# Head weights loaded third, seven products of zeros in TensorE's early gaps, and new instruction orders on all engines

### Which function is being tuned?

```python
h = jnp.maximum(_layernorm(x, axis=-1), 0.0)      # x (64, 128, 256), adj (64, 128, 128)
x = x + L0(h)   # per head (8 x 32): Xp = h Wp + bp; Xc = Xp C^T
                # attn = tanh(adj * (Xc Xp^T)); relu(attn Xp)
h = jnp.maximum(_layernorm(x, axis=-1), 0.0)
x = x + L1(h)   # L = (adj + I) scaled by degree^-0.5 on both sides; L (h W + b)
h = jnp.maximum(_layernorm(x, axis=-1), 0.0)
x = x + L2(h)   # Wh = h W; leaky_relu(Wh a1 + (Wh a2)^T), masked by adj > 0.5,
                # softmax(axis=1), times Wh, elu
h = jnp.maximum(_layernorm(x, axis=-1), 0.0)
x = x + L3(h)   # three times adj (x W) + b, relu after the first two
return x
```

### What does the change do?

The head weights' load moves ahead of stream 1's x. Four steps with 2, 1, 2 and 2 products of zeros go into TensorE's order, between the first steps of stream 0 and the transposes of streams 1 and 2; they write a part of `score_ps` that nothing reads before the scores overwrite it. All numbers of `START` are new, so that neighbouring steps change places on every engine. The branches for products with whole f32 weights in `gcn` and `wh` are added, but all four streams stay on the cut weights, so no such product is done.

```diff
 START = dict(
+    keep_warm=(5.89, 7.58, 9.43, 11.59),
     heads_hi=(7.41,),
-    heads_lo=(9.66,),
+    heads_lo=(11.1,),
...
-    stats0=(3.15, 4.4, 6.47, 6.8, 8.1, 8.8, 12.03, 11.1),
+    stats0=(3.14, 3.66, 7.14, 6.81, 8.09, 8.42, 9.89, 13.14),
...
-    normalise0=(4.74, 6.17, 9.36, 8.5, 10.49, 10.79, 15.26, 14.96),
+    normalise0=(4.71, 5.63, 10.21, 8.86, 10.51, 10.81, 15.37, 16.59),
...
-    transpose0g=(5.2, 6.63),
-    relu0g=(5.71, 7.14),
-    project0g=(7.1, 8.24),
-    project_out=(9.42, 16.03, 16.74, 24.3),
-    transform=(10.35, 16.97, 17.84, 25.84),
+    transpose0g=(5.18, 6.65),
+    relu0g=(5.88, 7.13),
+    project0g=(6.82, 8.24),
+    project_out=(9.42, 15.7, 17.35, 24.43),
+    transform=(10.29, 16.8, 18.23, 25.81),
...
-    scores=(12.07, 18.7, 23.7, 27.65),
+    scores=(12.46, 18.77, 23.49, 27.63),
...
-    transpose0=(None, 9.82, 11.26, 16.53),
+    transpose0=(None, 10.83, 11.92, 17.35),
...
-    project=(None, 13.65, 15.09, 22.25),
+    project=(None, 13.97, 15.38, 21.1),
...
-    load_heads=(3,),
+    load_heads=(1,),
...
+    KEEP_WARM = (2, 1, 2, 2)
...
+            def keep_warm(i):
+
+                for _ in range(KEEP_WARM[i]):
+                    mm(score_ps[:, 2, 0:P], zeros[:], zeros[:])
...
             def gcn(q):
...
+                s = q // PAIR
+                if s in GCN_HALVES:
+                    pe.wait_ge(s_w_lo["gcn"], 1)
+                    pe.wait_ge(s_hT_lo[1], nth("relu1_lo", q))
+                    last = by_nodes(bank_of(q)[:, 0:D], q, Wg_r, hT_r[s])
+                else:
+                    pe.wait_ge(s_w_gcn, 16)
+                    pe.wait_ge(s_hT_hi[1], nth("relu1", q))
+                    last = by_nodes_whole(bank_of(q)[:, 0:D], q, Wg_sb, hT[s])
+                last.then_inc(s_gcn_ps, 1)
```

More of the change, by code:

```diff
@@ L6 @@
 START = dict(
+    keep_warm=(5.89, 7.58, 9.43, 11.59),
     heads_hi=(7.41,),
-    heads_lo=(9.66,),
[L9 to L20, removed]
-    stats0=(3.15, 4.4, 6.47, 6.8, 8.1, 8.8, 12.03, 11.1),
-    variance0=(3.6, 5.04, 7.13, 7.25, 9.13, 9.25, 12.49, 12.6),
@@ L23 @@
-    scale0=(3.82, 5.25),
-    normalise0=(4.74, 6.17, 9.36, 8.5, 10.49, 10.79, 15.26, 14.96),
-    scale0p=(None, 7.47, 9.47, 13.6),
-    transpose0g=(5.2, 6.63),
-    relu0g=(5.71, 7.14),
-    project0g=(7.1, 8.24),
-    project_out=(9.42, 16.03, 16.74, 24.3),
-    transform=(10.35, 16.97, 17.84, 25.84),
-    transform_out=(11.42, 18.04, 19.46, 27.0),
-    to_nodes=(13.12, 20.84, 21.38, 28.69),
-    nodes_out=(13.85, 22.4, 22.88, 29.81),
-    scores=(12.07, 18.7, 23.7, 27.65),
-    mask_scores0=(13.31, 21.91, 24.93, 30.54),
@@ L36 @@
[L36 to L47, removed]
@@ L48 @@
-    transpose0=(None, 9.82, 11.26, 16.53),
-    relu0=(None, 10.55, 11.98, 17.46),
-    relu0_lo=(None, 11.43, 12.71, 18.8),
-    project=(None, 13.65, 15.09, 22.25),
[L52 to L102, removed]
+    heads_lo=(11.1,),
+    gcn_hi=(14.76,),
+    gcn_lo=(19.66,),
+    att_cols=(18.35,),
+    att_hi=(20.56,),
+    att_lo=(26.82,),
+    conv1_w_hi=(21.07,),
+    conv1_w_lo=(25.45,),
+    conv2_w_hi=(36.54,),
@@ new lines @@
+    conv2_w_lo=(42.83,),
+    conv3_w_hi=(25.54,),
+    conv3_w_lo=(29.67,),
+    bias_less_one=(30.9,),
+    stats0=(3.14, 3.66, 7.14, 6.81, 8.09, 8.42, 9.89, 13.14),
+    variance0=(3.6, 4.12, 7.59, 7.46, 8.74, 9.16, 13.47, 13.6),
+    scale0=(3.86, 4.77),
+    normalise0=(4.71, 5.63, 10.21, 8.86, 10.51, 10.81, 15.37, 16.59),
+    scale0p=(None, 7.85, 9.42, 13.86),
+    transpose0g=(5.18, 6.65),
+    relu0g=(5.88, 7.13),
+    project0g=(6.82, 8.24),
+    project_out=(9.42, 15.7, 17.35, 24.43),
@@ new lines @@
+    transform=(10.29, 16.8, 18.23, 25.81),
+    transform_out=(11.46, 18.06, 20.08, 26.98),
+    to_nodes=(13.44, 23.05, 27.11, 28.56),
+    nodes_out=(14.28, 23.96, 29.35, 29.83),
+    scores=(12.46, 18.77, 23.49, 27.63),
+    mask_scores0=(14.24, 20.44, 24.83, 30.56),
+    tanh0=(16.41, 22.06, 28.4, 31.81),
+    mask_scores1=(16.89, 21.57, 25.96, 29.01),
+    tanh1=(19.14, 23.01, 27.46, 30.3),
+    attend=(20.24, 24.61, 30.0, 32.92),
+    attend_out=(21.59, 26.06, 31.25, 34.74),
+    back=(22.61, 26.71, 32.0, 35.61),
@@ new lines @@
+    residual0=(23.77, 23.43, 28.16, 27.49, 32.81, 33.86, 36.43, 36.77),
+    degrees=(11.72, 18.02, 15.87, 22.7),
+    lap_a=(15.61, 18.51, 22.9, 23.83),
+    adj_mask=(16.39, 34.53, 15.67, 16.19),
+    lap_b=(21.07, 17.23, 16.54, 14.92),
+    lap_c=(22.33, 21.76, 29.09, 24.88),
+    transpose0=(None, 10.83, 11.92, 17.35),
+    relu0=(None, 11.94, 12.77, 18.54),
+    relu0_lo=(None, 12.57, 13.67, 19.77),
+    project=(None, 13.97, 15.38, 21.1),
+    normalise1=(24.37, 24.11, 28.76, 28.5, 33.27, 34.73, 38.4, 37.44),
@@ new lines @@
+    square1=(25.14, 33.28, 33.68, 35.88, 34.34, 37.33, 38.78, 37.81),
+    scale1=(28.19, 33.87, 34.77, 37.53, 35.84, 38.54, 40.55, 44.16),
+    transpose1=(25.49, 32.43, 31.07, 31.83, 36.15, 35.38, 44.74, 39.36),
+    relu1=(26.54, 33.02, 32.76, 35.22, 37.07, 36.28, 45.69, 39.89),
+    relu1_lo=(27.83, 33.53, 34.2, 35.69, 38.07, 37.11, 46.27, 41.63),
+    gcn=(29.09, 34.0, 34.67, 37.83, 38.54, 40.18, 47.88, 43.13),
+    gcn_out=(30.18, 35.31, 36.02, 38.92, 39.68, 43.47, 50.09, 45.03),
+    laplacian=(30.86, 36.05, 36.7, 39.53, 40.88, 44.62, 50.92, 46.09),
@@ new lines @@
+    residual1=(31.77, 37.69, 39.31, 40.34, 41.96, 45.89, 51.75, 47.15),
+    normalise2=(32.28, 38.66, 40.72, 40.98, 42.47, 46.68, 52.53, 48.46),
+    square2=(35.48, 39.18, 42.34, 41.36, 44.47, 54.18, 53.0, 49.62),
+    scale2=(36.74, 39.76, 46.54, 42.04, 45.07, 54.87, 54.01, 50.57),
+    transpose2=(32.69, 39.64, 41.55, 41.38, 42.88, 49.22, 52.95, 48.86),
+    relu2=(34.08, 40.77, 42.08, 42.74, 43.64, 51.81, 53.65, 49.36),
+    relu2_lo=(34.99, 41.31, 42.73, 43.15, 44.18, 54.46, 54.14, 49.77),
@@ new lines @@
+    wh=(36.8, 41.78, 47.21, 43.94, 45.28, 55.35, 54.65, 50.24),
+    wh_out=(38.21, 43.0, 48.2, 44.93, 46.62, 56.78, 55.67, 52.37),
+    spread=(39.24, 43.82, 48.73, 45.98, 47.16, 57.83, 56.2, 52.9),
+    z_out=(39.64, 44.22, 49.11, 46.38, 47.91, 59.2, 56.54, 53.4),
+    logits=(40.07, 44.83, 49.51, 46.94, 49.25, 59.6, 57.0, 53.93),
+    exp=(40.39, 45.31, 50.28, 47.53, 51.16, 60.07, 57.42, 54.57),
+    reciprocal=(41.24, 45.82, 50.8, 48.04, 51.68, 60.59, 57.94, 55.43),
+    normalise_probs=(41.56, 46.06, 51.36, 48.53, 51.92, 61.14, 58.17, 55.66),
@@ new lines @@
+    product=(42.47, 46.51, 51.81, 49.12, 52.37, 61.78, 58.96, 56.25),
+    elu_exp=(43.37, 47.26, 52.74, 50.02, 53.91, 62.92, 59.81, 57.16),
+    elu_relu=(43.86, 47.68, 53.16, 50.48, 54.78, 63.41, 60.23, 57.58),
+    residual2=(44.5, 48.13, 53.61, 50.93, 57.2, 63.86, 60.68, 58.33),
+    stats3=(45.42, 48.71, 55.1, 51.36, 58.01, 64.8, 61.11, 58.89),
+    variance3=(46.6, 49.17, 55.56, 52.46, 58.78, 65.45, 61.57, 59.81),
+    scale3=(47.41, 49.43, 56.15, 52.71, 59.03, 65.7, 61.82, 60.08),
+    normalise3=(48.62, 50.67, 57.81, 56.04, 61.71, 67.19, 63.59, 61.22),
@@ new lines @@
+    residual2_bias=(69.5, 66.76, 68.13, 67.44, 71.1, 68.82, 70.19, 72.24),
+    ah=(49.77, 51.32, 58.62, 56.7, 62.55, 68.54, 64.5, 61.9),
+    ah_out=(51.54, 52.1, 59.45, 58.3, 66.22, 69.39, 65.25, 64.08),
+    ah_lo=(52.13, 52.79, 59.89, 59.21, 66.64, 69.81, 65.67, 65.13),
+    conv1=(53.26, 60.36, 70.28, 66.35),
+    conv1_out=(54.96, 62.2, 71.39, 67.68),
+    conv1_hi=(55.82, 63.07, 72.61, None),
+    conv1_lo=(56.38, 64.18, 73.29, None),
+    support2=(57.95, 57.13, 64.94, 65.64, 74.77, 74.07, 71.79, 69.19),
@@ new lines @@
+    support2_out=(58.94, 58.56, 65.96, 66.67, 75.88, 75.09, 75.35, 72.46),
+    conv2=(59.38, 67.77, 76.9, 75.79),
+    conv2_out=(60.46, 68.52, 77.97, 76.67),
+    conv2_hi=(61.65, 70.13, 79.25, None),
+    conv2_lo=(62.11, 70.59, 79.71, None),
+    support3=(62.98, 63.79, 72.34, 73.36, 81.39, 80.46, 78.21, 79.07),
+    support3_out=(66.93, 65.52, 73.67, 75.62, 82.42, 81.71, 79.7, 80.57),
+    conv3=(75.48, 68.97, 77.99, 76.69, 82.85, 82.22, 80.14, 82.1),
+    residual3=(77.95, 73.91, 78.91, 77.61, 83.78, 83.35, 81.07, 82.92),
@@ L103 @@
+    store=(177.95, 173.91, 178.91, 177.61, 183.78, 183.35, 181.07, 182.92),
     load_x=(0, 2, 3.5, 5),
-    load_heads=(3,),
+    load_heads=(1,),
     load_transform=(4,),
@@ L143, in build @@
     LAST = STREAMS - 1
+    GCN_HALVES = (0, 1, 2, 3)
+    ATT_HALVES = (0, 1, 2, 3)
     SUPPORT2_HALVES = (0, 1, 2)
     SUPPORT3_HALVES = (0, 1, 2)
+    in_halves = {1: GCN_HALVES, 2: ATT_HALVES}
     WARM_UPS = 11
+    KEEP_WARM = (2, 1, 2, 2)
     EPS = 1e-5
@@ L468, in step @@
                 def step(q):
+                    s = q // PAIR
+                    to = hT_r[s][0] if s in in_halves[l] else hT[s]
                     act.wait_ge(s_hT_ps[l], nth(f"transpose{l}", q))
-                    nc.scalar.activation(chunks_of(hT_r[q // PAIR][0], q), bank_chunks(q),
-                                         ACT.Relu).then_inc(s_hT_hi[l], 1)
+                    nc.scalar.activation(chunks_of(to, q), bank_chunks(q), ACT.Relu).then_inc(s_hT_hi[l], 1)
```

(29 more changed lines are left out.)

### Where does the old version spend its time?

How to read it: one execution, slowest core, us unless ns; L and a number is a source line. 1 busy time by engine, 2 the same in 40 slices (tenths; PEclk the granted TensorE clock), 3 DMA queues, 4 the chain that set the end, 5 groups by cost and what they waited for, 6 DMA issues and landing times.

```text
span 95.8 us, 2259 instructions; the slowest of 8 cores (92.7 to 95.8 us)
## 1 busy us (share of the span) xinstructions
PE 86.2 (90%) x778; PEld 76.4 (80%) x778; DVE 71.5 (75%) x208; ACT 65.7 (69%) x177; POOL 52.6 (55%) x122
## 2 busy tenths in 40 slices
PE   5965988999977798969999999899999999999980
PEld 5954967978965685758998898697998999999960
DVE  0255886996999999999999899897899715411640
ACT  6014064999966999948898798998997467338330
POOL 3232543040976999577688868586979894000000
PEclk9999589999999999999999999999999999999999
DMA  2989989910000000000000000000000101010114
GB/s 57 154 178 316 276 213 262 312 47 0 10 0 0 3 0 7 0 3 0 0 7 0 0 0 0 0 3 7 0 0 0 52 3 62 3 48 6 55 55 164
DMA packets 6155, 5.52 MB, mean 58 GB/s; under 512 B 640, under 2 KB 5376, under 8 KB 6144
## 3 DMA queue, kind: packets, MB, share of 16 engines
q1 hardware_dynamic: 6144, 5.38, 21.0%
HBM read 4.33 MB, written 1.05 MB: 56 GB/s over the span
## 4 chain that ended last, share of the span: by engine, by line
PE 43%; DVE 18%; ACT 13%; POOL 10%; DMA 7%; issue 5%; SPq 1%; DVEq 0%; POOLq 0%; ACTq 0%
PE bank L758 24%; PE score_ps L758 16%; DMA Wp_sb<-w_heads 7%; POOL rstd L386 5%; DVE scores_sb L661 4%; DVE xn L632 3%; DVE mask L652 3%; ACT u L542 2%; POOL rstd L383 2%; DVE x_res L671 2%; ACT wh L523 2%; ACT squared L478 1%; DVE x_out L740 1%; POOL rstd L397 1%; ACT xn L485 1%
## 5 line engine op out<-in xcount | busy, mean ns | idle before, releaser
L661 DVE TENSOR_TENSOR scores_sb<-score_ps,adjT 128x1024 f32<-128x1024 f32 x8 | 9.6, 1214 | 0.9 <-PE score_ps L758 0.9
L386 POOL TENSOR_TENSOR rstd<-rstd,minus_half 128x1 f32<-128x1 f32 x16 | 9.4, 589 | 1.3
L512 ACT ACTIVATE scores_sb<-scores_sb 128x1024 f32<-128x1024 f32 x8 | 8.3, 1056 | 1.2 <-DVE scores_sb L661 1.1
L478 ACT ACTIVATE squared<-xn 128x256 f32<-128x256 f32 x16 | 6.6, 415 | 2.6 <-DVE xn L632 2.6
L599 DVE BATCH_NORM_STATS2 stats<-x_in 128x6 f32<-128x256 f32 x8 | 3.3, 422 | 5.5 <-DMA x_in<-x 5.5
L632 DVE TENSOR_SCALAR xn<-x_res,sums 128x256 f32<-128x256 f32 x16 | 6.7, 422 | 0.1
L359 POOL TENSOR_TENSOR W_r_lo<-W_sb,W_r_hi 128x512 fp32r<-128x512 f32 x3 | 3.9, 1305 | 4.8 <-ACT W_r_hi L455 4.8
L485 ACT ACTIVATE xn<-x_res,shift,rstd 128x256 f32<-128x256 f32 x8 | 4.8, 599 | 1.6 <-POOL shift L400 1.6
L758 PE MATMUL score_ps<-zeros 128*128 128x128 f32 x22 | 5.0, 424 | 1.0 <-POOL zeros L345 1.0
L562 ACT ACTIVATE u<-score_ps 128x256 f32<-128x256 f32 x8 | 3.0, 380 | 4.0 <-PE score_ps L758 4.0
L438 POOL TENSOR_TENSOR x_res<-x_res,b_sb 128x256 f32<-128x256 f32 x8 | 5.7, 746 | 0.1
(11 more groups left out here) (181 smaller groups left out, 342.1 us busy)
## 6 DMA issues: line engine op xcount, KB each, us to landing
out_x<-x_out SPq DMA_DIRECT2D x8, 128.0 KB, 1.8
x_in<-x SPq DMA_DIRECT2D x3, 256.0 KB, 6.4
W_sb<-w_conv SPq DMA_DIRECT2D x3, 256.0 KB, 7.0
adjT<-adj_t SPq DMA_DIRECT2D x4, 128.0 KB, 6.2
adj_in<-adj SPq DMA_DIRECT2D x4, 128.0 KB, 5.2
x_in<-x SPq DMA_DIRECT2D x2, 128.0 KB, 3.1
Wp_sb<-w_heads SPq DMA_DIRECT2D x1, 256.0 KB, 6.5
Wg_sb<-w_gcn SPq DMA_DIRECT2D x1, 256.0 KB, 5.0
```

The costliest lines, as they stand in the source:

```text
L386: nc.gpsimd.tensor_tensor(inv_std, inv_std, minus_half[:, 0:1], ALU.pow).then_inc(s_rstd[l], 1)
L478: nc.scalar.activation(squared[s][:, g, :], xn[s][:, g, :], ACT.Square, scale=1.0 / D, accum_out=squares[s][:, g:g + 1]).then_inc(s_square ...
L512: nc.scalar.activation(t, t, ACT.Tanh).then_inc(s_tanh[i], 1)
L661: nc.vector.tensor_tensor(scores_sb[s % SCORE_BUFFERS][:, part(i, HALF), :].rearrange("p r (c n) -> p (r c) n", n=PN), score_ps[:, part(i, ...
```

### How long did it take before?

| | before |
|---|---|
| time of three runs | 97.45, 96.16, 97.20 us (median 97.2) |
| profiled execution, span of the slowest core (core 1) | 95.8 us |
| spans of the eight cores | 92.7 to 95.8 us |
| busy, of the span | TensorE 90%, VectorE 75%, ScalarE 69%, GpSimd 55% |
| granted clock of TensorE, core 1, 9 to 10 / 10 to 12 / 12 to 13 us | 0.57 / 0.50 / 0.72 |
| the 16 head products of stream 0 | 3.31 us on core 1, 2.05 us on core 5 |
| VectorE busy, core 1, 25 to 30 / 30 to 35 / 35 to 50 us | 5.00 / 4.96 / 14.68 us |

### What happened to the run time?

Faster: a run takes 5.5% less time than it did.

| | before | after |
|---|---|---|
| median, measured side by side | 97.16 us (96.16 to 97.45) | 92.61 us (91.68, 91.69, 93.53 and one of 101.16) |
| ratio of the times, without those of 93.53 and 101.16 us | | 0.9454, 95% interval 0.9367 to 0.9541 |
| span of the slowest core, profiled execution | 95.8 us | 89.9 us (core 6) |
| TensorE busy, page of the slowest core | 86.2 us (90%) | 83.5 us (93%) |
| VectorE busy | 71.5 us | 68.2 us |

In the execution of 101.16 us two cores ran at a granted clock of 0.843 and two at 0.90, and in the one of 93.53 us one core ran at 0.981; the ratio leaves both out. The kernel became 5.5% faster, more than twice the 1.9 us forecast.

The account below looks back on a forecast made before the run. TensorE's chain was taken to set the pace in the first 15 us, with TensorE and VectorE nearly full afterwards. From 97.2 us, scores starting 1.8 us earlier and new orders worth nothing or a few tenths gave 95.3 us, range 93.9 to 96.7.

Parts of the forecast that it names:

- the new orders count as nothing or a few tenths: Behind the start of the scores: changed step orders gain nothing or a few tenths, as nearly all the same work stays.
- The early part: First 15 us: earlier head weights' load and seven products of zeros start the slowest core's scores 1.8 us earlier.
- the start of the scores carries one for one to the end: After the scores start, TensorE and VectorE are nearly full, so spans follow it: 12.57, 13.55, 14.78 give 93.6, 94.6, 95.8 us.
- the forecast of that start, 13.0 us: Slowest core: scores expected at about 13.0 us instead of 14.78 us, a gain of 1.8 us.
- The lower clock: Head products on the slowest core: granted clock 0.50 after two idle gaps, 3.31 us against 2.05 us, worth 1.3 us.
- mostly inside gaps: Early TensorE order: seven products of zeros, about 0.2 us each, said to fall mostly in idle time.
- the late x: Before the scores: second and third pairs of x still arrive late, the second about 0.7 us later, limiting the 2.3 us gain.
- The feared loss: Between 25 and 50 us: new orders open three or so waits of 1 us; slower by over 2% given 0.06.
- The 98.6 us given for that case: Whole kernel's time if three or so fresh 1 us waits come between 25 and 50 us and later x eats the early gain.

### Why was the prediction wrong?

The direction was right (faster) and the size was not: 95.3 us was forecast, range 93.9 to 96.7, and 92.6 us was measured. That the direction came out was luck: the part of the change that the forecast built on was worth nothing, and the part that it put at nothing made the kernel faster.

**The step that failed: the new orders count as nothing or a few tenths.** The forecast argued that nearly all the same work stays. The work did stay; what changed is how long TensorE waits for it. With the new orders alone, the head weights' load left in its old place and no products of zeros, the kernel took 92.01 us, against 97.09 us for the kernel before measured beside it. The main cause of the faster kernel is thus the new instruction order. From the start of the first scores to the end a core needed 81.0 us before, 76.0 us with the new orders alone and 75.9 us with the whole change (medians of the eight cores).

What the orders do could be split in two, by runs that took over one half each. The new places of the preparations (cuts of weights, degrees, masks, Laplacians) together with the first layer's new order gave 1.5 us of that stretch (81.0 to 79.5 us; the kernel took 94.89 us beside 97.28 us). The new orders of the last three layers alone gave 1.2 us (81.0 to 79.8 us; 95.79 us beside 96.58 us). Both together gave 5.0 us, 2.3 us more than the sum. Most of that difference lies in the second layer, where each half alone lost 0.8 to 1.0 us of its lead and both together 0.3 us. With the preparations alone the kernel took 94.87 us beside 97.28 us; with one cut of weights left in its old place it took 93.81 us beside 96.58 us, the same ratio (0.971 and 0.972). Which steps of the orders do this was not split further and stays open.

The trace before had the signs. VectorE was busy 24.6 of 25 us from 25 to 50 us, and the forecast took that as a limit. But three of its four mask instructions took 1.20 to 1.38 us in place of 0.28 us, each ending 0.14 or 0.15 us after a GpSimd instruction on 512 columns that was already running. VectorE's busy time on a core fell from 71.1 to 68.3 us with the same instructions. This waiting can be a part of the cause only: moving only the masks took 1.2 us from the 81.0 us, and the waits partly passed to other instructions, one group of which grew from 6.7 to 7.8 us; in the changed kernel, moving the masks back made that stretch 0.6 us longer (76.5 us) and cost nothing that the times show (92.24 us).

**The early part was put at 1.8 us and was worth nothing.** That the start of the scores carries one for one to the end held: in the kernel before, the end lies 81.0 us behind that start on three cores that start up to 2.2 us apart, and with the whole change it lies 75.85 to 76.43 us behind it on eight cores that start up to 1.5 us apart. But the forecast of that start, 13.0 us on the slowest core, missed: it was 14.02 us. With the earlier load and the products of zeros alone the kernel took 97.32 us (ratio 1.0038, 0.9997 to 1.0079). The lower clock did mostly go: with the early part alone, in none of nine executions did a core's mean granted clock fall below 0.99 (in a tenth, of 102.22 us, two cores ran at 0.84), while in 10 of 13 of the kernel before some core stood at 0.982 or lower and took 95.1 to 96.2 us, with the others mostly at 93 to 95. With the whole change, the execution of 101.16 us aside, one of three still had a core at 0.981 and took 93.53 us. In exchange the scores of the median core started at 13.37 in place of 12.75 us. Two things made it later. The products of zeros were put "mostly inside gaps", but the last two of them stood directly ahead of the scores on every core, on seven of the eight with the scores' input already there, and cost about 0.45 us. And the second pair of x landed later, so that the third pair's transposes started 0.3 us later in the median core (12.33 against 12.01 us); the forecast had named the late x. In the changed kernel, too, two products of zeros hold up transposes whose input is there, and its median core starts the scores at 13.02 us, against 12.62 us with the orders alone.

**The feared loss did not come.** New waits between 25 and 50 us were named as the way to a slower kernel; TensorE's idle time from 20 to 50 us fell from 2.7 to 0.1 us. The 98.6 us given for that case does not come out of its terms either: three waits of 1 us on top of 95.3 us make 98.3 us, and 100.2 us if the early gain of 1.8 us is lost as well and the start is 97.2 us.

### What carries over to other kernels?

When two engines are each busy for over 90% of a stretch, look at the length of single instructions there against the shortest of the same form: time that an engine spends held up by another counts as busy, and an order that spreads such instructions can give some of it back (1.2 us here by four masks alone). Measure a new order in parts and together, for parts of an order need not add up. At the start, where loads fill the DMA engines, an earlier load of one tensor can be a later load of another: list who waits for the others before counting the gain. Products that only keep the clock up belong where the next step's input is surely missing; elsewhere they delay it by their own length.

### What did the runs show of the hardware?

- A VectorE mask on 256 columns of f32 takes 0.28 us alone and 1.20 to 1.38 us when a GpSimd tensor_tensor on 512 columns is running. A one-column step of GpSimd did not do this: a mask took 0.28 us at 35.47 us in the changed kernel, while GpSimd ran its one-column pow (0.64 us from 35.15 us).
- In three of four executions of the kernel with only the masks moved, a single core ran at a mean granted clock of 0.964 and took about 3.3 us longer than the others (95.8 against 92.5 us). Why this happens more strongly than in the kernel before (0.982, about 1.5 us), whose order is the same up to the first mask, was not tried.
- Cores that run the same program on other data started the scores up to 2.4 us apart (12.35 to 14.78 us), and six of the eight then took 80.95 to 81.4 us to their end, so that one execution holds several trials of what an early delay costs.
